# Reordering the start of a decoder layer: context and value 0 ahead of own_q, wider weight DMAs, own attention one matrix later

### Which function is being tuned?

```python
x = x + own_attention(layernorm(x), w_qkv, w_o)          # rotary positions, causal, 32/8 heads of 16
h = layernorm(x)
r = rmsnorm(h, ln_weight)
q, k, v = r @ w_q.T, ctx @ w_k.T, ctx @ w_v.T            # w_*: 4096 x 512
p = softmax(q k^T + position_bias, masked)
x = x + (h + (p v) @ w_out.T)
x = x + layernorm(x) @ sum(alphas * bases).T
```

### What was edited?

`value 0` comes first in the order, and `ctx` is loaded ahead of it; the identity follows behind `value 0`. `own_q` and `own_kv` come in one DMA each. TensorE multiplies `value 0` before and behind the first turning of rows, then `own_q`, `own_kv`, `key 0`, then turns own keys and queries; the ten own steps go with key 1, value 1, key 2, value 2, key 3 instead of key 0 to value 2. `own_out` follows value 3 instead of key 3. The single matmuls on ones between the chunks of `own_q` are gone. ScalarE copies value 0 out earlier.

```diff
-WARM_START, WARM_ROWS, WARM_CHUNK, WARM_END = 9, 3, 1, 6
+WARM_START, WARM_QUERY, WARM_END = 9, 3, 6
...
-    order = [("own_q", 0), ("own_kv", 0), ("value", 0), ("key", 0), ("key", 1), ("value", 1), ("key", 2), ("value", 2)]
-    order += [("key", 3), ("own_out", 0), ("value", 3), ("key", 4), ("value", 4)]
+    order = [("value", 0), ("own_q", 0), ("own_kv", 0), ("key", 0), ("key", 1), ("value", 1), ("key", 2), ("value", 2)]
+    order += [("key", 3), ("value", 3), ("own_out", 0), ("key", 4), ("value", 4)]
...
-LOADS = {("own_q", 0): 4, ("own_kv", 0): 2, ("value", 0): 2}
+LOADS = {("value", 0): 2, ("own_q", 0): 1, ("own_kv", 0): 1}
...
                 sp.dma_start(x[:], d["x"]).then_inc(s_x, 16)
-                sp.dma_start(const[:, 0:P], d["const"][:, 0:P]).then_inc(s_ident, 16)
+                sp.dma_start(ctx[:].rearrange(flat), d["ctxT"]).then_inc(s_ctx, 16)
                 for m in range(NM):
                     load_matrix(m)
                     matrix = MATRICES[m]
+                    if matrix == ("value", 0):
+                        sp.dma_start(const[:, 0:P], d["const"][:, 0:P]).then_inc(s_ident, 16)
                     if matrix == ("own_q", 0):
                         sp.dma_start(const[:, P:], d["const"][:, P:]).then_inc(s_const, 16)
-                    if matrix == ("own_kv", 0):
-                        sp.dma_start(ctx[:].rearrange(flat), d["ctxT"]).then_inc(s_ctx, 16)
...
                 nc.scalar.activation(cT_hi[:].rearrange(flat), ctx[:].rearrange(flat), ACT.Copy).then_inc(s_chi, 1)
+                values_out(0)
                 act.wait_ge(s_rotq, 1)
...
-                values_out(0)
...
                 keep_busy(WARM_START)
+                pe.wait_ge(s_ctx, 16)
+                project(("value", 0), AB)
                 pe.wait_ge(s_ident, 16)
                 turn_rows(1, norm, s_ln[0], 4)
-                keep_busy(WARM_ROWS)
+                project(("value", 0), CD)
+                keep_busy(WARM_QUERY)
                 pe.wait_ge(s_rows, 1)
-                project_whole(NUMBER[("own_q", 0)], ownQ_PS, xT, busy=WARM_CHUNK).then_inc(s_used, 1)
+                project_whole(NUMBER[("own_q", 0)], ownQ_PS, xT).then_inc(s_used, 1)
                 project_whole(NUMBER[("own_kv", 0)], ownKV_PS[:, 0:2 * SKV * HD], xT).then_inc(s_used, 1)
-                pe.wait_ge(s_ctx, 16)
-                project(("value", 0), AB)
-                project(("value", 0), CD)
+                project(("key", 0), AB)
+                project(("key", 0), CD)
                 turn_own_keys()
                 turn_own_queries()
                 step = 0
-                for matrix in (("key", 0), ("key", 1), ("value", 1), ("key", 2), ("value", 2)):
+                for matrix in (("key", 1), ("value", 1), ("key", 2), ("value", 2), ("key", 3)):
...
-                project(("key", 3), AB)
+                project(("value", 3), AB)
                 turn_rows(2, attn, s_attn, 2)
-                project(("key", 3), CD)
+                project(("value", 3), CD)
                 pe.wait_ge(s_rows, 2)
                 project_whole(NUMBER[("own_out", 0)], ownOutPS, xT).then_inc(s_used, 1)
-                project(("value", 3), AB)
-                project(("value", 3), CD)
                 project(("key", 4), AB)
                 project(("key", 4), CD)
                 turn_rows(3, attn, s_ln[1], 8)
```

More of the change, by code:

```diff
@@ L672, in project_split, with project_whole @@
                     return ins
-                def project_whole(m, dst, lhs, chunks=range(DC), busy=0):
+                def project_whole(m, dst, lhs, chunks=range(DC)):
                     w = width(m) // DC
                     for c in chunks:
-                        if c > 0:
-                            keep_busy(busy)
                         pe.wait_ge(*raw_landed(m, c))
```

### Where does the old version spend its time?

How to read it: one execution, slowest core, us unless ns; L and a number is a source line. 1 busy time by engine, 2 the same in 40 slices (tenths; PEclk the granted TensorE clock), 3 DMA queues, 4 the chain that set the end, 5 groups by cost and what they waited for, 6 DMA issues and landing times.

```text
span 177.7 us, 2837 instructions; the slowest of 8 cores (172.3 to 177.7 us)
## 1 busy us (share of the span) xinstructions
PE 169.3 (95%) x1114; PEld 150.0 (84%) x1114; DVE 119.6 (67%) x192; ACT 74.4 (42%) x167; POOL 3.0 (2%) x9
## 2 busy tenths in 40 slices
PE   7886998999999999999999999999999999999994
PEld 7542788899899599999999999899999999976773
DVE  0219448969965978958767879844854668684762
ACT  2104339367366013135445348454263370909110
POOL 0100000000000030000000000000000000000010
PEclk9999999999999888898889998889998889999999
DMA  3899999999689877976690964995945934000001
GB/s 135 145 339 282 330 358 322 333 343 353 260 330 337 260 234 286 369 278 206 221 350 15 361 245 192 326 262 218 378 160 197 371 96 208 2 0 0 4 0 59
DMA packets 8365, 40.73 MB, mean 229 GB/s; under 512 B 1184, under 2 KB 1696, under 8 KB 4128
## 3 DMA queue, kind: packets, MB, share of 16 engines
q1 hardware_dynamic: 8352, 40.55, 67.2%
HBM read 40.28 MB, written 0.26 MB: 228 GB/s over the span
## 4 chain that ended last, share of the span: by engine, by line
PE 79%; DVE 7%; DMA 6%; SPq 4%; ACT 2%; issue 1%
PE psum L691 30%; PE psum L669 7%; PE psum L670 7%; PE psum L671 7%; DMA raw<-in_value 6%; PE psum L681 5%; PE psum L653 5%; PE psum L825 4%; PE psum L809 4%; DVE split_lo L398 3%; SPq L222 3%; PE psum L768 3%; DVE probs L417 2%; PE psum L719 1%; DVE probsT L425 1%
## 5 line engine op out<-in xcount | busy, mean ns | idle before, releaser
L398 DVE TENSOR_TENSOR split_lo<-raw,split_hi 128x1024 fp32r<-128x1024 f32 x28 | 33.9, 1220 | 6.1 <-ACT split_hi L281 6.1
L691 PE MATMUL psum<-xT,raw 128*128 128x128 f32 x256 | 33.7, 297 | 0.0
L691 PEld LDWEIGHTS psum<-xT,raw 128*128 128x128 f32 x256 | 33.2, 213 | 0.2
L691 PE MATMUL psum<-ctx,raw 128*128 128x128 f32 x256 | 31.6, 280 | 0.0
L691 PEld LDWEIGHTS psum<-ctx,raw 128*128 128x128 f32 x256 | 30.5, 196 | 0.1
L281 ACT ACTIVATE split_hi<-raw 128x1024 fp32r<-128x1024 f32 x28 | 29.0, 1048 | 2.3 <-DMA raw<-in_out 1.6
L308 ACT ACTIVATE xprobs<-xprobs,xnmax 128x128 f32<-128x128 f32 x32 | 12.5, 391 | 29.9 <-DVE xnmax L454 29.9
L290 ACT ACTIVATE probs<-probs,nmax 128x128 f32<-128x128 f32 x32 | 10.2, 391 | 11.1 <-DVE nmax L419 11.1
L669 PE MATMUL psum<-split_hi,head_hi 128*128 128x512 f32 x28 | 13.0, 463 | 0.0
L671 PE MATMUL psum<-split_hi,head_lo 128*128 128x512 f32 x28 | 11.4, 408 | 0.0
L670 PE MATMUL psum<-split_lo,head_hi 128*128 128x512 f32 x28 | 11.4, 407 | 0.0
(11 more groups left out here) (106 smaller groups left out, 244.2 us busy)
## 6 DMA issues: line engine op xcount, KB each, us to landing
raw<-in_key SPq DMA_DIRECT2D x8, 1024.0 KB, 14.0
raw<-in_query SPq DMA_DIRECT2D x8, 1024.0 KB, 6.8
raw<-in_out SPq DMA_DIRECT2D x8, 1024.0 KB, 7.6
raw<-in_value SPq DMA_DIRECT2D x7, 1024.0 KB, 9.2
pos<-in_pos SPq DMA_DIRECT2D x8, 256.0 KB, 13.1
raw<-in_own_q SPq DMA_DIRECT2D x4, 256.0 KB, 6.3
raw<-in_value SPq DMA_DIRECT2D x2, 512.0 KB, 8.9
raw<-in_own_out SPq DMA_DIRECT2D x1, 1024.0 KB, 17.4
```

Of the source, the lines that this page charges most:

```text
L398: nc.vector.tensor_tensor(half_of(split_lo, PLACE[m] % SPLIT, half), half_of(raw, m % RAW, half), half_of(split_hi, PLACE[m] % SPLIT, half ...
L691: ins = nc.tensor.matmul(dst[:, h * P:(h + 1) * P], weights, rows[:, c, :], start=c == 0, stop=c == DC - 1)
```

### What were the times without the change?

| | us |
|---|---|
| median of 3 runs | 173.9 |
| lowest, highest | 173.57, 195.34 |
| span of the profiled execution, slowest core | 177.7 |
| spans of its eight cores | 172.3 to 177.7 |
| TensorE matmul busy | 169.3 (95%) |
| TensorE weight load busy | 150.0 (84%) |
| VectorE busy | 119.6 (67%) |
| ScalarE busy | 74.4 (42%) |

### What was predicted before the run?

TensorE was taken as nearly always busy from about 20 us, so only the start and shifted later waits count: 173.9 + 0.5 + 0.3 + 0.2 = 174.9, rounded down to 174.6 us, range 171.8 to 176.8.

### Did it help?

The kernel now needs 9.1% more time.

The changed kernel takes 189.2 us (median of 4 runs, 187.7 to 189.7) against 173.7 us before: 15.5 us more, ratio 1.091 with a 95% interval of 1.084 to 1.098. The prediction was 174.6 us. The profiled execution of after spans 187.8 us on its slowest core. One remark on the one of before: its 177.7 us hold stretches behind 60 us at a granted clock of 0.81, which the runs of the same kernel beside the experiments hardly have (mean clock 0.98 and more on every core), so stages are compared here only up to 60 us.

A forecast was written before the change was run, and what follows sets the result against it.

The forecast's parts named there:

- Value 1 with its splits: In own attention: value 1 and its splits come two steps in, where VectorE is full, costing 0 to 0.5 us more.
- The start: First 20 us: own_q, now the last needed load, lands at about 14.6 us; key 0 ends 0.5 us later.
- its overlap: At the start: the overlap that four separate parts of own_q gave is lost, offsetting the early value 0.
- The second norm: Layer norm after own_out, 4.5 us: only key 4 (4.44 us) is left before the turning of rows, costing about 0.3 us.
- The way to the other side: Loading from 3 to 9 us: wider DMAs replace many small ones, own_q lands 3 us earlier, kernel takes 171.9 us.

### Why the prediction failed

**The main cause.** The change takes TensorE's schedule of own attention back by one matrix, which is two steps, but leaves the splits of values 1 and 2 where they stood between the steps in VectorE's and ScalarE's hand-written orders. Each of the four splits then stands behind the maximum of the step that TensorE computes right ahead of the half that needs the split: the second split of value 1, for instance, behind the maximum of step 2, whose scores come only behind the first half of value 1. So TensorE waits at four places, 4.6 to 6.9 us in all depending on the core. Around these waits its granted clock is 0.5 (1.2 of 2.4 GHz): on the slowest core for 3 to 7 us behind each of the four, on six of the others for 6 to 11 us over each of the two pairs. With own attention moved alone, in the kernel before, the time was 190.9 us; with the same move and the splits moved along it was 177.0 us (174.5 and 174.0 us without either). That is 13 to 14 us, and the measured 15.5 us but for about 2. The Trainium skill, "TensorE: Matmul & The Clock Gate", in the table at its head, calls the queues of ScalarE and VectorE strictly first in, first out; the trace agrees: the second split of value 1 was made at 40.1 us, behind a score step for which VectorE had idled 3.5 us, until 38.8 us, although ScalarE's part of that split was made by 36.1 us.

**The step that failed.** "Value 1 with its splits now comes two steps into own attention, where VectorE is full: 0 to 0.5 us more." The prediction saw that value 1 comes earlier and asked whether VectorE has time. It did not ask what stands in front of the split in VectorE's order. VectorE was busy for 4.75 of the 10 us from 40 to 50 us, less than the 9.25 before, and yet TensorE waited 4.6 to 6.9 us for its splits. The answer could be read from the code: the diff has no line in which a split moves.

**What the clock adds.** The prediction had no term for it. Filling the four waits with matmuls on zeros, which leave the waits and the result as they are, brought 189.2 down to 181.8 us, with the clock at 1.00 where it had been 0.66. About half of the loss is thus the clock and about half the waits, which the zeros filled for 7.1 us. The Trainium skill, "TensorE: Matmul & The Clock Gate", Part 1, says that the chip halves TensorE's clock when it sees it idle and gives it back with activity; the trace agrees: 0.5 behind each of the four waits on the slowest core, 1.00 when they were filled.

**The start.** Predicted: own_q is now the last load that holds TensorE up, lands at about 14.6 us, and its overlap is lost, 0.5 us. Measured: key 1 starts 1.0 us later than the same point before, slowest core against slowest, and 1.6 us later by the medians of the eight cores. The direction was right; that the size came near is in part luck, as the mechanism was another. own_q landed at 13.1 to 14.5 us, and no core waited for it: TensorE was still at value 0. It had waited for that matrix for 1.9 to 5.0 us, took 2.9 to 3.75 us for its first half, and on the slowest core idled 0.7 us more for the identity, until 10.7 us, and multiplied the second half at half clock (3.45 us, against 1.88 on cores at full clock). So own_q started at 15.6 us there. As a cause of the 15.5 us the start is out: with the new start and own attention as before the kernel took 177.7 us, including 3 us of matmuls put in for the test.

**The second norm.** Predicted 0.3 us, since only the multiplication of key 4 is left to cover it; measured a wait of 1.1 us (1.3 us where the splits were moved). Key 4 took 3.7 us here rather than the 4.4 us of the profile before, where it ran at 0.81 of the clock, while the norm's chain kept its 4.5 us. A cover priced at a low clock was too long.

**The way to the other side** was faster loading by wide DMAs: own_q 3 us earlier and 171.9 us in all. It did not come: own_q landed 0.1 to 1.5 us ahead of the 14.6 us, not 3, and found TensorE busy.

**What stays open.** With the splits moved along, the changed kernel has no such wait, and cores at full clock end at 172 to 173 us, where those of the changed kernel took 182.5 to 187.8 us. Yet it took 190.1 us on its slowest core, since in each run two or four cores were held at a low clock (in the profiled run four, at 0.81 from about 77 us to the end); with the identity loaded first as well, the same kernel took 175.6 and 176.4 us in two runs and 190 in four. The Trainium skill, "TensorE: Matmul & The Clock Gate", Part 1, describes a peak-current limiter that takes a whole die to 13/16 (0.81) under dense matmuls of several cores. The level agrees. The extent agrees only in some runs: of the eight runs of these two kernels that took 189 to 191 us three had one whole die low (cores 0 to 3, or 4 to 7), four had two cores alone, and one had cores 2, 3, 6 and 7, and so two of each die. Why it came in the changed kernel with its splits moved and not in the kernel before with own attention and splits moved alike, at 177.0 us, was not settled.

### What carries over to other kernels?

Where every engine runs a hand-written order, moving work on one of them moves its place against all the others. Before pricing such a change, write for each producer on another engine what stands ahead of it, and look for an item there that waits for something behind its consumer. An engine that is waited for while its own busy share falls, as VectorE's did here, points at the order and not at the load. And a wait of TensorE can cost twice its length or more: here 4.6 to 6.9 us of waits cost 13 to 16 us, as the clock around them was low too.

### What did the runs show of the hardware?

Behind waits of 1.3 to 2.8 us the granted clock was 0.5, and the 128x512 matmul took 0.63 us in place of 0.39. Matmuls on zeros in the waits kept it at 1.00.

The granted clock of a profile seems to miss a fall now and then. On cores 2 and 6 of the changed kernel it reads 1.00 over the whole start, yet the four matmuls of the first half of value 0, behind waits of 4.4 and 4.2 us, took 3.75 us, as on cores 3 and 4 at 0.50, and the four of the second half 1.88 us.

Besides 1.0 and 0.5 there is a third level, 0.81. It came in patches in the profile of the kernel before (stretches of 6 to 15 us on every core, between 59 and 148 us), on none of the profiled cores of the changed kernel, and with the splits moved along in the changed kernel it held two or four cores, in the profiled run two of each die, for 110 us to the end: 188 us against 172 us for the same work.
